# Layer two begins with 28 rows; rows, exponentials and roots change their turns in layers three and four

### Which function is being tuned?

```python
x = layernorm(x + L0(x, adj))   # graph convolution, two batch norms
x = layernorm(x + L1(x, adj))   # U from eigh of the normalised Laplacian:
                                #   h = relu((U^T x) W1 + b1); U (h W2 + b2)
x = layernorm(x + L2(x, adj))   # attention over 256 edges, softmax by source node
x = layernorm(x + L3(x, adj))   # two graph convolutions, then four LSTMs over windows of 1 to 4 nodes
```

### What was edited?

FIRST, the rows with which layer two begins, goes from 48 to 28 rows, and their statistics and norm terms are taken within the twisted run. VectorE scales groups 4 to 6 in place of ScalarE; the other rows' statistics stand in the first turns of layer two. GpSimd normalises one row of the groups 6 to 15 instead of 0 to 9. In layers three and four the rows are normalised one turn earlier, the exponential is taken one turn later, and the roots come last in ScalarE's turn.

```diff
-FIRST, REST = slice(0, B * 3 // 4), slice(B * 3 // 4, B)
+FIRST, REST = slice(0, 28), slice(28, B)
-LEAD = 6
-AHEAD = 8
-HOLD = 12
+LEAD = FIRST.stop // TPG
+BY_ACT = 4
+AHEAD = 6
+HOLD = 8
+POOL_ROWS = 6
...
 # GpSimd
-            for g in range(G - LEAD):
+            for g in range(POOL_ROWS, G):
+                if g == LEAD:
+                    pool.wait_ge(f1["ready"], 4)
...
 # VectorE: norm_step(k) is step k of finish_norm(FIRST), with its own waits
                     if rnd == ROUNDS - 1:
                         chained[0] += 1
-                        if chained[0] > HOLD:
-                            row_stats(min(1, FIRST.stop - seen[0]))
+                        if chained[0] > HOLD and seen[0] < FIRST.stop:
+                            row_stats()
+                        elif chained[0] > HOLD and first_norm:
+                            norm_step(first_norm.pop(0))
...
-            row_stats(FIRST.stop - seen[0])
+            row_stats(max(0, FIRST.stop - seen[0]))
+            for k in first_norm:
+                norm_step(k)
...
-            finish_norm(FIRST)
...
+            input_root(FIRST)
             from_sqrt()
             need(pick)
             link(axpy(top, sg[:, 53:54], sg[:, 39:40], top))
             link(v.tensor_scalar(top, top, 0.0, 0.5, ALU.is_le, ALU.subtract))
             v.tensor_scalar(Z[:, :], Z[:, :], top, sc(TWOS), ALU.mult, ALU.mult).then_inc(s_ask, 1)
-            input_root(FIRST)
...
+            def scale_group(g):
+
+                dve.wait_ge(f1["lin"], g + 1)
+                v.tensor_tensor(group(HT, g).rearrange("p (b d) -> p b d", d=D),
+                                bank[lin_bank(g)][:, :].rearrange("p (b d) -> p b d", d=D),
+                                rstd[:, g * TPG:(g + 1) * TPG].unsqueeze(2).to_broadcast([N, TPG, D]),
+                                ALU.mult).then_inc(f1["lin_scaled"], 1)
+
+            scale_group(BY_ACT)
             from_pe()
             v.tensor_copy(UT[:, :], bank[0][:, N:2 * N]).then_inc(f1["u"], 1)
-            row_stats(B)
+            for g in range(BY_ACT + 1, LEAD):
+                scale_group(g)
+            row_stats(8)
...
-                if t == L1 + 5:
+                if t == L1 + 7:
                     need(n[0])
                     finish_norm(REST)
-                if t == L1 + 6:
-                    input_root(REST)
-                    input_shift(REST, 3)
...
+                if t == L1 + 7:
+                    input_root(REST)
+                    input_shift(REST, 3)
                 if t - L1 - 4 in range(G):
...
-                    add_and_stats(t - L1 - 4, bank[3][:, :], f1["res"], f1["added"])
+                    add_only(t - L1 - 4, bank[3][:, :], f1["res"], f1["added"])
+                    if t - L1 - 4 < 3:
+                        row_stats(10)
+                    else:
+                        stats_of(t - L1 - 4, f1["added"])
+                    if t - L1 - 4 in (4, 5, 6):
+                        stats_of(t - L1 - 8, f1["added"])
...
-                if t - L2A in range(G):
-                    normalise(t - L2A, g2["normed"], TPG // 2)
+                if t - L2A + 1 in range(G):
+                    normalise(t - L2A + 1, g2["normed"], TPG // 2)
...
-                if t - L3A in range(G):
-                    normalise(t - L3A, k3["normed"])
+                if t - L3A + 1 in range(G):
+                    normalise(t - L3A + 1, k3["normed"])
...
 # ScalarE
-            for g in range(LEAD):
+            for g in range(BY_ACT):
                 scaled_rows(g)
...
-                    if g + LEAD < G:
-                        act.wait_ge(f1["ready"], 1 if (g + LEAD) * TPG < FIRST.stop else 3)
-                        scaled_rows(g + LEAD)
+                    if LEAD - 1 <= g < G - 1:
+                        act.wait_ge(f1["ready"], 3)
+                        scaled_rows(g + 1)
...
-                    for k in range(TPG if g >= G - LEAD else TPG - 1):
+                    for k in range(TPG if g < POOL_ROWS else TPG - 1):
...
-                if t == L1 + 5:
+                if t == L1 + 7:
                     norm_sqrt(REST)
-                norm_sets(t, L1 + 4)
-                if t - L2A in range(G):
-                    g = t - L2A
+                if t - L2A + 1 in range(G):
+                    g = t - L2A + 1
...
+                for k in range(2):
+                    if t == L2A + 5 + HALF * (k + 1):
+                        act.wait_ge(x2["exp_in"], k + 1)
+                        a.activation(pr[:, k, :], le[:, k, :], ACT.Exp).then_inc(x2["exp"], 1)
                 if t - L2A - 3 in range(G):
...
-                for k in range(2):
-                    if t == L2A + 4 + HALF * (k + 1):
-                        act.wait_ge(x2["exp_in"], k + 1)
-                        a.activation(pr[:, k, :], le[:, k, :], ACT.Exp).then_inc(x2["exp"], 1)
...
-                norm_sets(t, L2B + 2)
...
+                norm_sets(t, L1 + 4)
+                norm_sets(t, L2B + 2)
...
 # TensorE: scaled(g) waits for lin_scaled (groups 4 to 6) or lin_copied
-            pe.wait_ge(f1["u"], 1)
-            t.matmul(bank[0][:, N:2 * N], ZT[:, :], QT[:, :], start=True, stop=True).then_inc(s_pe, 1)
-            for g in range(4, AHEAD):
-                lin(g)
+            lin(4)
+            lin(5)
+            pe.wait_ge(f1["u"], 1)
...
+                    if g == 0:
+                        t.matmul(bank[0][:, N:2 * N], ZT[:, :], QT[:, :], start=True, stop=True).then_inc(s_pe, 1)
-                    if g + AHEAD < G:
+                    if g + AHEAD < LEAD + 4:
                         lin(g + AHEAD)
+                    elif LEAD <= g < G - 4:
+                        lin(g + 4)
```

More of the change, by code:

```diff
@@ L257, in build @@
         d0 = stage_sems("l0d", "affine tr added")
-        f1 = stage_sems("l1", "w_sum w_centred turned turned_copied lin lin_copied ready u normed normed_pool hid hid_relu val val_copied res added")
+        f1 = stage_sems("l1", "w_sum w_centred turned turned_copied lin lin_copied lin_scaled ready u normed normed_pool hid hid_relu val val_copied res added")
         g2 = stage_sems("l2a", "normed normed_act rooted shifted tr tr_copied proj q_copied v_copied gath weights node_copied relu logit")
@@ L654, in _, with norm_step @@
             seen = [0]
+            first_norm = list(range(7))
+            norm_at = {}
+            def norm_step(k):
+                Q = FIRST
+                me, mo, qe, qo = stx[:, Q, 1], stx[:, Q, 4], stx[:, Q, 2], stx[:, Q, 5]
+                if k == 0:
+                    need(n[0])
+                    norm_at[0] = did(v.tensor_tensor(lnt[:, 0, Q], me, mo, ALU.subtract))
+                if k == 1:
+                    norm_at[1] = did(v.tensor_tensor(lnt[:, 1, Q], qe, qo, ALU.add))
+                if k == 2:
+                    norm_at[2] = did(v.tensor_tensor(mean[:, Q], me, mo, ALU.add))
+                if k == 3:
+                    need(norm_at[0])
+                    norm_at[3] = did(v.tensor_tensor(lnt[:, 0, Q], lnt[:, 0, Q], lnt[:, 0, Q], ALU.mult))
+                if k == 4:
+                    need(norm_at[1])
+                    norm_at[4] = did(v.tensor_scalar(lnt[:, 1, Q], lnt[:, 1, Q], 1.0 / D, EPS, ALU.mult, ALU.add))
+                if k == 5:
+                    need(norm_at[2])
+                    norm_at[5] = did(v.tensor_scalar(mean[:, Q], mean[:, Q], 0.5, None, ALU.mult))
+                if k == 6:
+                    need(norm_at[4])
+                    axpy(lnt[:, 2, Q], lnt[:, 0, Q], 0.25, lnt[:, 1, Q]).then_inc(s_acta, 1)
             def row_stats(k=1):
@@ L1156, in _, with add_only, stats_of @@
             input_shift(FIRST, 1)
+            def scale_group(g):
[5 more added lines that the diff above has]
+            scale_group(BY_ACT)
             from_pe()
             v.tensor_copy(UT[:, :], bank[0][:, N:2 * N]).then_inc(f1["u"], 1)
-            row_stats(B)
-            def add_and_stats(g, src, ready, signal):
+            for g in range(BY_ACT + 1, LEAD):
+                scale_group(g)
+            row_stats(8)
+            def add_only(g, src, ready, signal):
                 dve.wait_ge(ready, g + 1)
                 v.tensor_tensor(group(X, g), src, group(X, g), ALU.add).then_inc(signal, 1)
+            def stats_of(g, signal):
                 dve.wait_ge(signal, g + 1)
@@ L1168, in add_and_stats @@
                     did(v.bn_stats(stx[:, g * TPG + k, :], tile(X, g, k)))
+            def add_and_stats(g, src, ready, signal):
+                add_only(g, src, ready, signal)
+                stats_of(g, signal)
             def with_row(dst, src, row):
@@ L1231, in _ @@
                     with_row(buf[2][g % 2][:, :], bank[2][:, :], b2b).then_inc(f1["val_copied"], 1)
+                if t == L1 + 7:
+                    input_root(REST)
+                    input_shift(REST, 3)
                 if t - L1 - 4 in range(G):
                     dve.wait_ge(f1["normed"], t - L1 - 3)
```

(19 more changed lines are left out.)

### What does the profiler show before the change?

How to read it: one execution, slowest core, us unless ns; L and a number is a source line. 1 busy time by engine, 2 the same in 40 slices (tenths; PEclk the granted TensorE clock), 3 DMA queues, 4 the chain that set the end, 5 groups by cost and what they waited for, 6 DMA issues and landing times.

```text
span 1154.3 us, 17446 instructions
## 1 busy us (share of the span) xinstructions
PE 996.6 (86%) x4380; PEld 729.8 (63%) x4380; DVE 867.7 (75%) x3794; ACT 628.1 (54%) x1986; POOL 255.0 (22%) x808
## 2 busy tenths in 40 slices
PE   4888877777777886688998989989999999999996
PEld 3666666666666543266886657788543446668885
DVE  6999988888888899999586778776454345455776
ACT  2333333333333897956786751136796455556555
POOL 6444444444444101010200000000000000000496
PEclk9999999999999998989899999999999999999998
DMA  6000000000000000001000000000000000000013
GB/s 176 1 1 2 2 1 2 1 1 1 1 1 1 1 1 1 0 1 74 1 2 1 1 1 1 1 1 1 1 0 1 0 1 1 1 0 1 10 47 91
DMA packets 11667, 12.46 MB, mean 11 GB/s; under 512 B 688, under 2 KB 9136, under 8 KB 11312
## 3 DMA queue, kind: packets, MB, share of 16 engines
q1 hardware_dynamic: 11568, 11.37, 3.3%
HBM read 7.17 MB, written 4.19 MB: 10 GB/s over the span
## 4 chain that ended last, share of the span: by engine, by line
PE 50%; DVE 37%; issue 6%; ACT 5%; POOL 1%; DVEq 1%; ACTq 0%; POOLq 0%
PE bank L2083 14%; PE bank L2091 9%; PE bank L1693 6%; DVE RT L584 4%; DVE sm L584 4%; ACT OT L1636 2%; DVE sm L782 2%; PE bank L1993 2%; PE bank L1980 2%; DVE scr L579 2%; PE bank L1944 1%; PE bank L2028 1%; PE bank L2017 1%; PE bank L1894 1%; PE bank L1884 1%
## 5 line engine op out<-in xcount | busy, mean ns | idle before, releaser
L1693 PE MATMUL bank<-RT 128*128 128x128 f32 (+62 forms) x504 | 172.9, 441 | 76.6 <-DVE RT L584 73.8
L1693 PEld LDWEIGHTS bank<-RT 128*128 128x128 f32 x504 | 126.6, 311 | 125.2 <-DVE RT L584 122.9
L2083 PE MATMUL bank<-H,wih_sb 128*128 128x256 f32 (+2 forms) x624 | 203.0, 474 | 2.1 <-ACT OT L1636 2.1
L1636 ACT ACTIVATE OT<-bank,bsum 128x256 f32<-128x256 f32 (+2 forms) x312 | 150.7, 566 | 92.7 <-PE bank L2091 78.0
L2083 PEld LDWEIGHTS bank<-H,wih_sb 128*128 128x128 f32 x624 | 117.3, 190 | 79.2 <-issue 48.9
L1404 ACT ACTIVATE colw<-buf,mt 128x1 f32<-128x1 f32 x126 | 37.2, 295 | 176.6 <-POOL mt L453 176.6
L522 POOL TENSOR_TENSOR lnt<-stx 128x16 f32<-128x16 f32 x3 | 1.0, 333 | 525.5 <-DVE stx L1320 525.5
L2091 PE MATMUL bank<-OT,whh_sb 128*128 128x256 f32 (+2 forms) x384 | 113.8, 439 | 3.7 <-DVE OT L1309 3.7
L2091 PEld LDWEIGHTS bank<-OT,whh_sb 128*128 128x128 f32 x384 | 72.0, 190 | 39.1 <-issue 13.6
L1693 PE MATMUL bank<-RT,buf 128*128 128x127 f32 (+62 forms) x252 | 84.7, 434 | 0.7 <-DVE buf L584 0.6
L1297 DVE TENSOR_TENSOR OT<-OT 128x256 f32<-128x256 f32 (+2 forms) x48 | 23.7, 495 | 73.4 <-ACT OT L1636 73.4
(11 more groups left out here) (526 smaller groups left out, 2388.4 us busy)
## 6 DMA issues: line engine op xcount, KB each, us to landing
out<-X SPq DMA_DIRECT2D x16, 256.0 KB, 2.6
wih_sb<-wih SPq DMA_DIRECT2D x1, 1024.0 KB, 5.1
whh_sb<-whh SPq DMA_DIRECT2D x1, 1024.0 KB, 7.2
mat<-mats SPq DMA_DIRECT2D x1, 704.0 KB, 4.6
adj_sb<-adj SPq DMA_DIRECT2D x1, 64.0 KB, 1.9
adjT_sb<-adj_t SPq DMA_DIRECT2D x1, 64.0 KB, 1.9
X<-x SPq DMA_DIRECT2D x4, 0.5 KB, 10.7
col<-cols SPq DMA_DIRECT2D x1, 23.0 KB, 1.9
```

Source lines behind the costliest of these rows:

```text
L1636: ins = a.activation(cut(to, w), cut(gate_bank(w, h, j), w), GATE_FN[j], bias=bsum[:, 4 * (w - 1) + j:4 * (w - 1) + j + 1])
L1693: return t.matmul(dst, column.to_broadcast([N, N]), sel, start=True, stop=True)
L2083: ins = t.matmul(cut(gate_bank(w, h, j), w), wih_sb[:, w - 1, j * D:(j + 1) * D], x_in, start=(w < SKIPS or i == 0 or j in (0, 2)), stop=( ...
```

### How fast was the old version?

| | us |
|---|---|
| median of 3 runs | 1157.86 |
| the profiled execution | 1156.03 |
| its span | 1154.3 |
| TensorE (PE) busy | 996.6 (86%) |
| VectorE (DVE) busy | 867.7 (75%) |
| ScalarE (ACT) busy | 628.1 (54%) |
| GpSimd (POOL) busy | 255.0 (22%) |
| chain of waits | PE 50%, DVE 37%, issue 6%, ACT 5% |

### What did the forecast say?

It took VectorE's chain of small steps to Z, then TensorE's turns through layer two, as the bound. Layer two 3 us, rows 2, exponentials and roots 2: about 7 us off 1157.86, predicting 1151.0 us, between 1146.0 and 1156.0.

### What happened to the run time?

Change in run time: -1.1%.

The changed kernel took 1143.63 us, the median of 4 runs (1143.25 to 1144.54), against 1157.84 us for the kernel before on the same chip: a ratio of 0.9889, with a 95% interval of 0.9877 to 0.9902, 14.2 us less. The profiled execution of after took 1143.25 us, its span is 1141.5 us, 12.8 us shorter than that of before. Two executions of the kernel before in a later call, of 2258.61 and 3384.94 us, were in a slow state and are left out of the ratios.

A forecast was written before the change was run, and what follows sets the result against it.

The forecast's parts named there:

- the one for layer two: Layer two: Z's earlier arrival, less 2 us for late scaling by ScalarE, gains about 3 us.
- The parts in layers three and four: Layers three and four: rows a turn ahead gain 2 us, exponentials and roots another 2 us.
- Z comes about 4.1 us earlier: VectorE's path to Z: row statistics (3.57 us) and norm terms (1.14 us) leave it, so Z comes about 4.1 us earlier.
- The 0.4 us allowed for a fuller chain: VectorE's chain ahead of Z: four more gaps are filled, at an estimated 0.1 us each.
- TensorE gains no more than Z does, perhaps 1 us of idle time: Layer two's start: a product is only moved behind the first with U, so TensorE gains no more than Z, perhaps 1 us.
- Given back: I take 2 us: Layer two's last turns: ScalarE's scaling of a group, 1.14 us, now stands between two products; 2 us lost.
- Rows a turn ahead, 2 us: Layer three's first turns and layer four's start: rows normalised a turn ahead shorten waits on them, gaining 2 us.
- Exponentials and roots, 2 us: Layers three and four: ScalarE's copies no longer stand behind exponentials and roots, gaining another 2 us.
- The way to the other side: Layer two: VectorE's 36 leftover rows and late scaling cost 0.5 us in all 16 turns, about 1160 us; slower 0.07.

### Why the prediction had the direction right and the size wrong

The prediction was 1151.0 us, a gain of about 7 us, in a range of 1146 to 1156; the time is 1143.63 us, a gain of 14.2 us by the medians and of 12.8 us in the two profiles. The main cause of the outcome is in layer two: VectorE no longer takes 18 row statistics and the norm steps between the end of the twisted run and Z, so Z comes 4.34 us earlier, and TensorE, no longer idle ahead of Z, keeps its full clock. With only the part in layer two in place the kernel took 1149.9 us against 1157.5 us before, and its layer two ended 6.4 us earlier, as in the changed kernel. The second cause are the roots, moved to the end of ScalarE's turn: putting only them back cost 2.7 us. The third are the rows a turn ahead: putting only them back cost 2.1 us. Putting only the exponentials back cost 1.3 us, less than the scatter of the runs.

The term that failed is the one for layer two, put at 3 us, which came to 6.4 us. The parts in layers three and four were put at 4 us and came to about 6.

Point by point:

- "Z comes about 4.1 us earlier": right, 4.34 us. The 3.57 us of statistics and 1.14 us of norm terms left the path. The 0.4 us allowed for a fuller chain were not needed: the norm at the chain's end comes 0.28 us later, but the chain's last round already began 0.29 us later (513.25 us against 512.96), ahead of the waits that were filled. Putting 18 statistics back there brought Z 3.59 us and the end of layer two 5.2 us later.
- "TensorE gains no more than Z does, perhaps 1 us of idle time": this step failed. From Z's last step to the last product of layer two TensorE took 2.1 us less than before, at least 1.6 us of it by the clock. The prediction has no term for the clock. In the profile before, the 34 instructions from 552.0 to 558.3 us took 5.98 us at a granted clock of 0.62, behind 5.4 us without work; in the profile after the clock is 1.00 there. Keeping TensorE busy in that gap of the old kernel, with nothing else changed, shortened the way from Z to the end of layer two by 1.6 us, and letting the gap come back in the new kernel lengthened it by 1.6 us. The profile before held that 0.62 already. The Trainium skill, "TensorE: Matmul & The Clock Gate", section "Loop structure matters more than you think", shows a loop with a long wait for DMA between matmuls, in which TensorE goes cold and the next matmul runs slow; this case's traces agree, for a wait on VectorE, with 0.62 behind a gap of 5.4 us, 0.50 in a stretch behind 4.2 us, and 1.00 where the gap was filled.
- "Given back: I take 2 us" for the groups that ScalarE scales late: too large. ScalarE does stand between two products there, but over all the turns of layer two TensorE's idle time rose only from 0.48 us (558.3 to 612.4 us before) to 1.43 us (548.7 to 606.0 us after), 0.95 us. This and the missing clock make up most of the 3.4 us by which layer two was put too low.
- Rows a turn ahead, 2 us: right in size, 2.1 us, in part by luck. It came from the turns of layer three, where TensorE's weight loads had waited up to 1.36 us for VectorE's rows, and not from the start of layer four: there normalised rows still stand on the chain, and 1.4 us of difference between the two profiles went with the clock, 0.75 before and 1.00 after. With only the part in layer two in place, and so with the old rows, the way from there to the end took 400.9 us, against 401.0 in the changed kernel.
- Exponentials and roots, 2 us: too small, and it joined two moves that work differently. The third root was a 3.41 us wait of ScalarE with TensorE's copies behind it, 3.6 us where it stands and 2.7 us in the whole. The exponential was a wait of about the same length, 3.80 us, and moving it brought 1.3 us. The difference is what stands behind the wait. Behind the root came copies that were ready to go, and TensorE, which had stood idle 2.00 us in those two turns, was idle for 0.05 us after the move. Behind the exponential comes VectorE's chain to the attention weights, which TensorE must have some turns later: its wait for ScalarE's copies fell from 4.09 to 1.58 us, but its wait for the weights grew from 1.86 to 3.39 us. The profiles alone hide even the 1.3 us: layer three's first half took 65.99 us with only the exponentials put back and 65.71 us in the changed kernel, since the changed kernel's mean clock there was 0.95 and not 0.97. The changed kernel with 18 statistics put back ahead of Z has the same layer three, had 0.97 too, and took 64.66 us. The Trainium skill, "Perfetto Trace Analysis", section "Tensor Engine Instruction (MATMUL, LD_WEIGHTS)", calls ScalarE and VectorE strictly first-in, first-out; the 3.4 us at the root, with copies behind it that needed nothing from it, agree.
- The way to the other side, VectorE overloaded in the first turns and ScalarE late in all of them, 1160 us: it did not come. TensorE's idle time in the turns rose by the 0.95 us named above, and not by 8.

The 14.2 us of the medians and the 12.8 us of the two profiles differ because the profiled execution of before took 1156.03 us, 1.8 us under its median, and that of after 1143.25 us, 0.4 us under its own; the ratio of 0.9889 stands for 12.9 us. Not settled: why the kernel before varies by up to 4 us from run to run. The late parts undone one at a time (roots 2.7, exponentials 1.3 and rows 2.1 us) add up to 6.1 us, in keeping with the 6.3 us between the part in layer two alone and the whole, but each has a scatter of about 2 us on either side. Nothing was put back singly within layer two but the statistics, so the new order of the groups, the scaling on VectorE and GpSimd's other rows are not told apart; beside Z and the clock they have about 0.5 us at most between them.

### What carries over to other kernels?

When work leaves a serial stretch during which TensorE is idle, price the clock of what follows as well: look up the granted clock of the stretch behind the gap before adding up instruction times. When an in-order engine waits for one small result, look at what stands behind it: here, with independent work behind it, moving the small step later gave back the whole wait on the spot; where a consumer further on still needed the same chain, a good part of the wait changed engines. And before calling a gain lost behind a later wait, compare stretches at like clock: most of what seemed lost at the softmax was a longer time at the low clock in the one trace it was compared with.

### What did the runs show of the hardware?

Around Z, the granted clock fell at the end of a gap or just behind it. Before, it was 1.00 from 549 to 550 us and 0.50 from 550 to 551 us, and the gap ended at 550.28 us. With the statistics put back, TensorE's first product behind the gap started at 549.53 us; the mean was still 0.95 from 546 to 551 us, and then 0.50 from 551 to 553 us.

Whether and how long a gap costs clock is not the same in each run. Layer three's first half has the same code and the same 5.03 us of TensorE idle time in the changed kernel and in the one with 18 statistics put back ahead of Z, and TensorE was busy 60.68 us at a mean clock of 0.95 in the first and 59.63 us at 0.97 in the second. From 762 to 768 us, at the start of layer four, the mean was 0.75 in the kernel before and 0.57 in the same kernel with products added ahead of Z; with only the part in layer two in place, and the code of before from there on, it was 1.00. Runs of the one unchanged kernel went with it: in one call three took 1155.1 to 1155.7 us at a mean granted clock of 0.981, and four 1157.5 to 1158.0 us at 0.976 to 0.978. Differences of 2 us in this kernel are better read from distances within a trace than from a few medians.

In the chain's last round VectorE took 28 row statistics and six norm steps into its waits in place of 30 statistics, four small steps more, and the round took no longer for it: its first step started 0.29 us later than before, its norm 0.28 us later.
